# Value tiles and a layer norm move into a layer's opening; two expert gathers move into attention

## The diff under test

For the first batch of every layer, the four value tiles and the statistics of the second batch's norm go from group 0 into the opening, between the fourth P tile and the modulation products, and POOL normalises the second batch before attention begins. The second batch's T1 tiles and P tiles 0 and 1 go from group 1 into group 0, and SP stores and reads stack 0 of the second batch in group 0 in place of group 1. Batches after the first keep their places. In layer two POOL waits for the first score tile of attention before it gathers the expert rows of batch 2, combines them, gathers those of batch 3 and combines them.

```diff
@@ other_work @@
     own = {
         0: [... ("LN1a", 0) ... ("V", 0) ... ("LN1b", 0) ... ("V", 1) ... ("LN1c", 0) ...
-            (2, "A", [("V", 2)]), (2, "C", [("V", 3)])],
+            (2, "A", [("V", 2)]), (2, "C", [("V", 3)])] if b else
+           [(0, "B", [("T1", 0)]), (0, "C", [("T1", 1)]), (1, "A", [("T1", 2)]), (1, "C", [("P", 0)]), (2, "C", [("P", 1)])],
...
+        if not b and g == 1 and (kind == "T1" or kind == "P"):
+            continue
@@ banks, opening @@
+        for t in range(TT):
+            take(phase, "V", t)
@@ SP @@
-                        if g in (1, 3):
-                            stack(b + (B * l + 1), (0, 3)[g // 2])
+                        if g == (1 if b else 0):
+                            stack(b + (B * l + 1), 0)
+                        if g == 3:
+                            stack(b + (B * l + 1), 3)
@@ POOL @@
+            def normalise_second(l):
+                normalise(1, B * l + 1, 1, EPS[l], (("tr1_done", B * l * KC + KC), ("tr2_done", B * l * KC + KC)))
             dots_of(0)
+            normalise_second(0)
             pool.wait_ge(S["st_mm"], 1)
...
+            normalise_second(1)
             pool.wait_ge(S["ys_done"], 16 * TILES)
             pool.wait_ge(S["xm_done"], 2 * TT)
+            pool.wait_ge(S["st_mm"], NU * NG * B + 1)
             gather(2)
+            combine(2)
             gather(3)
-            combine(2)
+            combine(3)
             beside_attention(1, 0)
-            combine(3)
...
             load_ada(pool, 2, "ld_ada2", 0, 6)
+            normalise_second(2)
@@ PE, opening @@
                     for tile in range(QT - 1):
                         qk_tile(it, tile)
+                    for t in range(TT):
+                        v_tile(t)
@@ DVE, opening @@
                     for tile in range(QT - 1):
                         low_part(it, tile)
+                    dve.wait_ge(S["ld_w"], 16 * (l + 1))
+                    for t in range(TT):
+                        v_out(t)
                     if l != 1:
                         modulation_half_out(l, 1, BANK[when[0], "M", (l, 1)])
+                    if l == 0:
+                        dve.wait_ge(S["ld_x"], 16)
+                    if l == 2:
+                        dve.wait_ge(S["xr_done"], 2 * TT)
+                    for part in "abc":
+                        statistics(1, it + 1, b + 1, part)
                     for g in range(2):
...
-                dve.wait_ge(S["ld_w"], 16 * (l + 1))
-                if l == 0:
-                    dve.wait_ge(S["ld_x"], 16)
```

## What the kernel has to compute

```python
h = modulate(layernorm(x), shift, scale)            # every layer
q, k, v = split(h @ w_qkv + b_qkv)
attn = softmax(q @ k.T * 18 ** -0.5)                # per batch and head, 512 x 512
x = x + gate * (attn @ v @ w_proj + b_proj)
xn = modulate(layernorm(x), shift2, scale2)
# layer one: four experts, the best two of each token, weighted and added
# layers two and three: x = x + gate2 * (gelu(xn @ w1 + b1) @ w2 + b2)
# between layers two and three: x = x + ((x @ U) @ R - x @ U) @ U.T, with U from a QR
# decomposition (64 Householder reflections) and R a matrix exponential
```

## The kernel as it stood

| | us |
|---|---|
| median of 3 runs | 1815.78 |
| the three runs | 1803.8, 1815.78, 1816.03 |
| the profiled execution, its own time | 1808.17 |
| its span, first to last instruction | 1806.4 |

### One profiled run, no edit

How to read it: one execution, slowest core, us unless ns; L and a number is a source line. 1 busy time by engine, 2 the same in 40 slices (tenths; PEclk the granted TensorE clock), 3 DMA queues, 4 the chain that set the end, 5 groups by cost and what they waited for, 6 DMA issues and landing times.

```text
span 1806.4 us, 27875 instructions
## 1 busy us (share of the span) xinstructions
PE 1629.7 (90%) x9533; PEld 1062.3 (59%) x9533; DVE 1108.0 (61%) x2234; ACT 943.2 (52%) x1698; POOL 602.3 (33%) x1349
## 2 busy tenths in 40 slices
PE   6879899899889998997779999999988899998998
PEld 4434456445678887876334454479854344443897
DVE  4747667664454546473777777554446688874544
ACT  2346445566555555553257566654432576667543
POOL 0346555655355557565433544010000000100100
PEclk8789979899999999998689999999996899999999
DMA  6543333424383354442312322120104133222000
GB/s 192 166 130 105 128 119 104 137 78 168 103 271 119 115 199 154 152 140 77 123 63 84 104 69 93 57 71 1 45 4 132 54 93 107 70 90 70 17 27 27
DMA packets 100975, 183.44 MB, mean 102 GB/s; under 512 B 12077, under 2 KB 54456, under 8 KB 100722
## 3 DMA queue, kind: packets, MB, share of 16 engines
q1 hardware_dynamic: 90094, 145.97, 25.2%
q0 software_dynamic: 8352, 33.20, 5.8%
q10 hardware_dynamic: 2388, 2.48, 0.5%
HBM read 133.18 MB, written 60.05 MB: 107 GB/s over the span
## 4 chain that ended last, share of the span: by engine, by line
PE 62%; DMA 11%; DVE 10%; ACT 7%; issue 4%; POOL 3%; SPq 3%; ACTq 0%; DVEq 0%; POOLq 0%
PE ps L1267 13%; PE ps L1278 12%; PE ps L1132 6%; PE ps L1121 6%; PE ps L1010 5%; DVE mx L1953 4%; DMA qk_rows<-qk 4%; PE ps L1108 3%; PE ps L1017 3%; PE ps L1061 3%; DMA ks<-qk_rows 3%; ACT pT L1543 2%; SPq L506 2%; DMA w2raw<-in_w 1%; PE ps L1031 1%
## 5 line engine op out<-in xcount | busy, mean ns | idle before, releaser
L1953 DVE TENSOR_REDUCE mx<-ps 128x1 f32<-128x512 f32 x768 | 482.3, 681 | 102.0 <-PE ps L1108 98.9
L1543 ACT ACTIVATE pT<-ps 128x512 f32<-128x512 f32 x768 | 411.0, 601 | 242.2 <-PE ps L1121 241.3
L1108 PE MATMUL ps<-ks,qs 54*128 54x512 f32 x768 | 296.0, 497 | 67.8 <-DMA ks<-qk_rows 59.6
L1121 PE MATMUL ps<-qs,ks 56*128 56x512 f32 x768 | 278.2, 467 | 5.8 <-DMA qs<-nmT 2.3
L1887 DVE TENSOR_TENSOR gl<-gf,gh 128x512 fp32r<-128x512 f32 x171 | 119.0, 697 | 192.5 <-ACT gh L1457 191.6
L1121 PEld LDWEIGHTS ps<-qs,ks 56*128 56x128 f32 x768 | 120.6, 194 | 169.7 <-issue 105.4
L1132 PE MATMUL ps<-pT,vaug 128*32 128x512 f32 x1536 | 212.1, 621 | 6.1 <-ACT pT L1543 6.1
L1278 PE MATMUL ps<-w2h,gh 128*128 128x288 f32 x684 | 207.4, 303 | 3.6 <-DVE tmpx L1987 1.9
L1278 PE MATMUL ps<-w2l,gh 128*128 128x288 f32 x684 | 202.7, 296 | 0.0
L1278 PE MATMUL ps<-w2h,gl 128*128 128x288 f32 x684 | 202.2, 296 | 0.0
L1108 PEld LDWEIGHTS ps<-ks,qs 54*128 54x128 f32 x768 | 125.3, 204 | 106.1 <-DMA ks<-qk_rows 69.3
(11 more groups left out here) (292 smaller groups left out, 3111.9 us busy)
## 6 DMA issues: line engine op xcount, KB each, us to landing
qk_rows<-qk SPq DMA_DIRECT2D x96, 252.0 KB
w1raw<-in_w SPq DMA_DIRECT2D x39, 576.0 KB, 4.3
w2raw<-in_w SPq DMA_DIRECT2D x39, 432.0 KB, 4.9
qs<-qk_rows SPq DMA_DIRECT2D x96, 144.0 KB
ks<-qk_rows SPq DMA_DIRECT2D x96, 144.0 KB
expert_out<-expert_out POOLq DMA_DIRECT2D x8, 1152.0 KB, 6.3
htok<-expert_rows SPq DMA_DIRECT2D x11, 768.0 KB, 6.6
qs<-qk_rows SPq DMA_DIRECT2D x96, 72.0 KB
```

The lines of the kernel that those rows point to most:

```text
L1108: ins = mm(bank(n), qs[at:at + KMAX, buf, h // 2, qt * P:(qt + 1) * P], ks[at:at + KMAX, buf, h // 2, :], start=True, stop=True, tile_posi ...
L1121: ins = mm(bank(n), ks[at:at + KROW, b % 2, h // 2, kt * P:(kt + 1) * P], qs[at:at + KROW, b % 2, h // 2, :], start=True, stop=True, tile_ ...
L1543: A(pT[:, kt % 2 * HG + i, :], bank(BANK[when[0], "score", (g, kt, i)]), ACT.Exp, scale=SCALE).then_inc(S["exp_done"], 1)
L1953: V.tensor_reduce(mx[:, g % NG, qt, column(i):column(i) + 1], bank(BANK[when[0], "max", (g, qt, i)]), AX.X, ALU.max).then_inc(S["mx_done"], 1)
```

## Measured

The kernel now needs 2.7% less time.

| | before | after |
|---|---|---|
| median of four runs, us | 1813.8 | 1760.5 |
| profiled execution, us | 1808.17 | 1758.09 |
| its span, us | 1806.4 | 1756.3 |
| mean granted clock of TensorE | 0.930 | 0.948 |

The ratio is 0.9729, with a 95% interval from 0.9673 to 0.9785: faster by 2.7%. The forecast was 1768 in a range of 1743 to 1796. The two profiled executions differ by 50.1 us, where the sum said 42.6.

What follows compares the result with a forecast made beforehand. TensorE, busy 90% of the span, was taken as the bound, with waits for stacks costing their length and a lower clock. Layer sums of -11.8, -20.1 and -10.7 made -42.6, giving 1765.6, predicted as 1768 us, range 1743 to 1796.

Steps and rivals of the forecast that it cites:

- The wait at group 2 and the clock behind it: First batch, group 2: waits of 9.5, 6.3 and 7.6 us for stack 0 go, plus 2.5 of clock per layer.
- The slack of stack 0: Second batch's stack 0 lands near 32.8, group 2 begins near 33.6: about 1 us left, the largest single risk.
- the wait only moves: Rival, chance 0.14: stack 0 lands late and group 2 waits 5.5 us, 8 per layer with clock, total 1791.
- What is late next: Group 3 of the first batch waits for its maxima's rows, late behind stack 1: +1.5 us in layers two and three.
- The reflections of layer one: Layer one's group 2: reflections at 8.5 us each outlast two key tiles of some 7.4; +2.5 us (0 to 6).
- Openings of layers one and three: Value tiles moved there lie only partly in waits and delay the first maxima: +2.4 us and +2.1 us.
- Layer two's opening: Moving the gathers out removes the 6.9 us put down to them between second low part and first maxima; counted -6.0.
- Gathers hurt attention: Rival, chance 0.08: gathers make stacks and maxima's rows of layer two's first batch late, +14 us, total 1782.
- Group 0: First batch: T1, P 0 and P 1 bring 6.0 us in, value tiles take 4.75 out: +1.3 in each layer.
- The range's low end: About 1743: value tiles at low clock, full 4.9 at combine, no reflection or group 3 wait, clock back in group 0.
- The rival of a clock that stays low: Rival, chance 0.04: PE stays at the lower clock through groups 0 to 2 of every layer, 72 us more, 1840.
- Combines: Layer two, group 1: splits no longer run under the second combine, -2.6 us (0 to -4.9).

Runs made afterwards that it cites:

- first run: The changed kernel as it stands, first timing against the kernel before: ratio 0.9729, profiled execution 1758.09 us.
- second run: The changed kernel timed again without any edit, on one chip with three of the experiments: ratio 0.9738 to the kernel before.
- e5: Kernel before, with only layer two's gathers and combines of batches 2 and 3 moved behind attention's first score on GpSimd: ratio 0.999.
- e1: Changed kernel, but SP issues stack 0 of the second batch in group 1, behind the maxima's rows of group 2: ratio 0.9967 to the kernel before.
- e6: Changed kernel with the second batch's T1, P 0 and P 1 back in group 1 and SP's old order for stack 0: ratio 0.9945 to the kernel before.
- e10: As e6, but SP issues stack 0 of the second batch in group 0, ahead of the maxima's rows of group 2: ratio 0.9953 to the kernel before.
- e9: Changed kernel with P 1 of the second batch one key tile later in group 0: a single run, 1754.33 us.
- e7: Changed kernel with the second batch's P 2 and stack 1 moved into group 1 of the first batch: ratio 0.9756 to the kernel before.
- e2: Changed kernel with the gathers of batches 2 and 3 back in layer two's opening, combines still in attention: ratio 0.977 to the kernel before.
- e3: Changed kernel with the value tiles behind the modulation and gate products in the openings of layers one and three: a single run, 1748.16 us.
- e4: Changed kernel with the second DMAs of ones moved from each layer's beginning to group 1 of the first batch: a single run, 1765.04 us.
- e8: e7 plus earlier norm statistics, T1, P 0, P 1 and stack 0 for batches 1 and 2: ratio 0.9901 to the kernel before.

## Looking back

### Why the prediction was right, point by point

The sum by terms, from first score to first score, with both profiled executions of the changed kernel against the one of before (layers one / two / three):

| term | forecast | first run | second run |
|---|---|---|---|
| opening | +2.4 / -6.0 / +2.1 | +0.1 / -3.0 / -0.9 | +1.6 / -6.6 / +2.0 |
| group 0 | +1.3 / +1.3 / +1.3 | -0.3 / +1.8 / +0.2 | -0.1 / +1.5 / +0.2 |
| group 1 (with the splits) | -6.0 / -8.6 / -6.0 | -5.9 / -7.6 / -5.9 | -5.9 / -10.7 / -5.9 |
| group 2, up to group 3's first score (waits, clock, reflections) | -9.5 / -6.8 / -8.1 | -9.2 / -7.8 / -9.7 | -10.1 / -6.8 / -9.9 |
| group 3 | 0 / 0 / 0 | +1.5 / -0.6 / +1.5 | 0.0 / +2.2 / 0.0 |
| layer | -11.8 / -20.1 / -10.7 | -13.8 / -17.1 / -14.7 | -14.5 / -20.4 / -13.6 |

The wait for group 3's rows ends with its first score, so it lies in the row of group 2. Together -42.6 forecast, -45.6 and -48.5 measured. The rest, -4.4 in the first run and +2.5 in the second, lies in stages that the change doesn't touch; layer one's batches 1 to 3, up to the last group, took 256.1 before, 248.0 in the first run and 256.1 in the second. A single profiled stage is not exact either: in e5, which doesn't touch layer one, group 1 of that layer is 3.1 longer than before. Terms of 1 to 3 us are therefore weak where the two runs differ.

**The wait at group 2 and the clock behind it** came within 2 us in every layer: group 2 of layer three has 14.8 of PE, 14.7 forecast, at clock 1.00. e1, e6 and e10 show that it is the stack, and that tiles and queue are both needed. The prediction treated them as one step. A reader of it would have given each half some of the 23.4 us; by themselves they bring nothing that can be measured. (The waits that it names add up to 40.7 of the page's 59.6; it doesn't say where the other 19 are.)

**The slack of stack 0** was put at about 1 us in layer three and is 1.7 by the issue of its reads; "the wait only moves" did not come about. e9 shows how near it was.

**What is late next**: 1.4, 1.5 and 1.1 in front of group 3 in the first run, 0.6, 2.4 and 1.0 in the second, where 0, 1.5 and 1.5 stood. The rows are late because SP holds them behind stack 1, as the prediction said; e7 removes that. The reflections of layer one wait 1.1, not 2.5, but that layer's group 3 waits 1.4 in the first run: there the sum holds by luck. What the forecast lacks is group 3 itself: behind these short waits it ran at 0.89, 1.00 and 0.88 in the first run and at 1.00, 0.78 and 1.00 in the second, which is its +1.5 and +2.2. That the wait brings the lower clock is not shown; a wait of 1.1 was followed by 0.88 in one execution and 1.00 in another (layer one of e2).

**Openings of layers one and three.** +2.4 and +2.1 were sized for gate products at the level they had before. At that level the second run has +1.6 and +2.0. In the first run they ran at the higher one and the cost went away. So the term was right for one state of the clock, and the trace of before could not tell that there are two.

**Layer two's opening**, -6.0, came out at -3.0 and -6.6. The first maxima come 4.3 and 6.1 sooner; in the first run the second stack then binds and gives 1.3 back, which the prediction had named. That gathers are the cause rests on e5, 49.4 to 42.7. From the second low part to the first maxima it took 19.1 in the profiled execution of the kernel before, the only one that has the gathers in that stretch, and 12.8 to 14.8 in the other twelve. What makes the opening 42.5 in one execution and 46.4 in another is open. *Gathers hurt attention* came true by a third in e5; in the changed kernel group 2 of layer two opens without a wait.

**Group 0** is the term that was mis-sized, by 1 to 1.5 in layers one and three. Its clock in layer three is 0.84 where the value tiles' stretch had 0.68, so a longer list of work took no longer. The range's low end had that, the forecast not. The rival of a clock that stays low did not come about: groups 1 and 2 of layer three ran at 1.00.

**Combines.** Splits are back at 0.69 to 0.75 us in group 0, and the combine of batch 2 runs beside reductions that take 679 ns each, as elsewhere. One small instruction was caught, the negation of the maxima (0.17 to 0.18 us where no combine runs beside it); it ends with the combine's step L817:

```profile
868.18 0.69 DVE L1959 TENSOR_TENSOR hTl<-hTraw,hTh 128x512 fp32r<-128x512 f32 x1 [0.89 <-ACT hTh L1540]
...
883.29 1.85 DVE L1975 TENSOR_SCALAR nm<-mx 128x16 fp32r<-128x16 f32 x1
```

```profile
882.46 2.65 POOL L817 TENSOR_TENSOR ga<-ga,gates 128x1152 f32<-128x1152 f32 x1
```

```profile
L1970 DVE TENSOR_REDUCE mx<-ps 128x1 f32<-128x512 f32 x13 | 8.0, 679 | 0.0
```

The Trainium skill ("SBUF — State Buffer", Who interferes with whom) says that a reduction never contends with GpSimd on this chip, while a `tensor_scalar` can, and then waits for the whole of GpSimd's instruction; the rows of the reductions and of the negation agree.

This negation is where the combine still costs, and the prediction has no term for it. Behind it the reductions start late, PE waits for them, and group 1 of layer two took 14.8 at a clock of 0.88:

```profile
886.01 0.50 PE L1136 MATMUL ps<-qs,ks 56*128 56x512 f32 x1 [1.00 <-DVE mx L1970]
```

```profile
882.30:897.10 14.80, 13.59 (x76) 5.28 (x72) 12.87 (x22) 9.49 (x18) 12.36 (x11) 0.88 0.51 151
```

In the second run the negation fell on the end of one of the combine's steps and waited little:

```profile
885.07 0.21 DVE L1975 TENSOR_SCALAR nm<-mx 128x16 fp32r<-128x16 f32 x1
```

and group 1 took 11.6 at 1.00. With the same order of work there, the negation took 1.6 to 2.2 us in the first run, e1 and e3, and group 1 14.5 to 14.9; it took 0.2 to 0.4 in the second run, e2 and e4, and group 1 11.6 to 11.9. So a caught negation goes with 3 us, 1 of waiting and 2 of lower clock; no experiment moves it by itself.

### What to carry to other kernels

A step that hands data on through a queue has two places, that of the work and that in the queue, and it is early only if both are: moving one moved the wait under another name (15.4 us for the stack in e1, 13.3 for the rows in e10). Before moving a transfer forward, list what then stands behind it in its queue and when that is needed; `gates` behind stack 0 cost e8 more than its waits were worth. And fill waits only where there are some: the first batch had 23 us of them, the later ones, in layer three, were nearly all PE.

### What the runs showed of the hardware that was not expected

The same instructions in the same order took 3.08 us in one execution and 5.5 to 5.9 in another, by the level of TensorE's clock; a gain or cost of 2 us read in a single trace of such a stretch can't be put down to the change. The Trainium skill ("TensorE: Matmul & The Clock Gate", Part 1: The HAM clock gate) says that the count of slow matmuls at one kernel's start varies from run to run; here the same is seen in the middle of a kernel. Storing two tiles and reading a stack back took 15.6 us from the issue of the first store where both tiles were ready together (layer three of e1), and by the estimate above 11.3 from the last low part where the first had been stored before.
